# Layer 1's norm: sums, centring and squares on ScalarE instead of VectorE

### What does this kernel compute?

```python
# layer 0
h = jnp.maximum(_layernorm(x, axis=-1), 0.0)
x = x + (jnp.matmul((adj == 1), h) + h)
# layer 1
h = jnp.maximum(_layernorm(x, axis=-1), 0.0)
wh = h @ weight_w
e = (wh @ a_src)[:, None] + (wh @ a_dst)[None, :]
e = jax.nn.leaky_relu(e, negative_slope=0.01)
attention = jax.nn.softmax(jnp.where(adj > 0, e, -1e9), axis=1)
x = x + (attention @ wh + bias)
# _layernorm: (x - mean) / sqrt(var + 1e-5)
```

### Which lines change?

ScalarE gets `norm` at r = 2 in turns 1 to 15: four row sums by Copy with an accumulated output, the mean, four centrings by Identity with a bias per row, four squares with an accumulated output, the variance, and the square root that it had. VectorE loses `centre` there, and does `scale` at r = 4 instead of 3. The projection is copied out by ScalarE at r = 6 in three operations; VectorE keeps the minimum (`limit`). The columns `s_col` and `d_col` now lie interleaved in one tile. The last turn's `take_wh` and the norm of the last superblock stay on VectorE, with `s` and `d` copied out in one operation.

```diff
--- before.py
+++ after.py
@@ -91,8 +91,8 @@
         ident = sb("ident", [P, P], F32)
         ones = sb("ones", [P, P], F32)
         pack4 = sb("pack4", [P, W4], BF16)
-        s_col = sb("s_col", [P, T], F32)
-        d_col = sb("d_col", [P, T], F32)
+        sd = sb("sd", [P, T, 2], F32)
+        s_col, d_col = sd[:, :, 0], sd[:, :, 1]
         w_cat = sb("w_cat", [D, D + 2], F32)
         wh_mean = sb("wh_mean", [P, D], F32)
         bias_b = sb("bias_b", [P, D], F32)
@@ -314,6 +314,7 @@
             sem("pair_masks"))
         pair_done, pair_copied = sem("pair_done"), sem("pair_copied")
         pair_stored = [sem("pair_stored0"), sem("pair_stored1")]
+        limit_ready, act_chain = sem("limit_ready"), sem("act_chain")
         scaled, high_ready, high_taken, mid_ready = (
             sem("scaled"), sem("high_ready"), sem("high_taken"), sem("mid_ready"))
         partial_chain, partial_ready = sem("partial_chain"), sem("partial_ready")
@@ -563,15 +564,21 @@
                     nc.vector.scalar_tensor_tensor(out=h1, in0=h1, scalar=0.0, in1=over_d(inv),
                                                    op0=ALU.max, op1=ALU.mult).then_inc(h1_ready, 1)
 
+                got = psum[:, 6, 0:SUP * (D + 2)].rearrange("p (k n) -> p k n", k=SUP)
+
+                def limit(sup):
+
+                    dve.wait_ge(projected, done(sup + 1))
+                    dve.wait_ge(exp_ready, done(sup))
+                    nc.vector.tensor_scalar(d4, got[:, :, D + 1], SAFE, None, ALU.min).then_inc(limit_ready, 1)
+
                 def take_wh(sup):
 
                     dve.wait_ge(projected, done(sup + 1))
                     dve.wait_ge(g_built, done(sup))
                     dve.wait_ge(wh_stored, sup * 16 + 16)
-                    got = psum[:, 6, 0:SUP * (D + 2)].rearrange("p (k n) -> p k n", k=SUP)
                     nc.vector.tensor_copy(wh[:, :, 0:D], got[:, :, 0:D])
-                    nc.vector.tensor_copy(s_col[:, bass.ds(sup * SUP, SUP)], got[:, :, D])
-                    nc.vector.tensor_copy(d_col[:, bass.ds(sup * SUP, SUP)], got[:, :, D + 1])
+                    nc.vector.tensor_copy(sd[:, sup * SUP:sup * SUP + SUP, :], got[:, :, D:D + 2])
                     nc.vector.tensor_copy(small[:, 5, :], got[:, :, D])
                     nc.vector.tensor_scalar(d4, got[:, :, D + 1], SAFE, None, ALU.min).then_inc(wh_copied, 1)
 
@@ -581,7 +588,7 @@
                 clamp(0, 0)
                 for stage, k in ((2, 0), (1, 1), (2, 1)):
                     norm_early(stage, k)
-                LINKS = NB + 4 + 5
+                LINKS = NB + 5
                 count = [0]
 
                 def body(turn, pair=None):
@@ -612,12 +619,12 @@
                             add_parts(turn, r // 2 - 1)
                         if first(turn):
                             pass
-                        elif r == 2:
-                            centre(turn - 1)
-                        elif r == 3:
+                        elif r == 4:
                             scale(turn - 1)
+                        elif r == 6 and last_turn(turn):
+                            take_wh(turn - 1)
                         elif r == 6:
-                            take_wh(turn - 1)
+                            limit(turn - 1)
                         for j in range(2 if pair is not None else 0):
                             if r == SPREAD_AT[j]:
                                 spread_pair(pair, j)
@@ -892,9 +899,44 @@
                     act.wait_ge(x1_ready, sup + 1)
                     act.dma_start(x1_sups[sup], x1_sup).then_inc(x1_stored, 16)
 
-                def root(sup):
-                    act.wait_ge(var_ready, sup + 1)
+                def root():
+                    act.wait_ge(var_ready, 1)
                     nc.scalar.activation(small[:, 1, :], small[:, 2, :], ACT.Sqrt).then_inc(dev_ready, 1)
+
+                def norm(sup):
+
+                    LN = 4
+                    act.wait_ge(turned, done(sup))
+                    for b in range(SUP):
+                        last = nc.scalar.activation(square[:, b, :], x1_sup[:, b, :], ACT.Copy,
+                                                    accum_out=small[:, 0, b:b + 1])
+                    last.then_inc(act_chain, 1)
+                    act.wait_ge(act_chain, sup * LN + 1)
+                    nc.scalar.activation(small[:, 6, :], small[:, 0, :], ACT.Copy, scale=-1.0 / D).then_inc(act_chain, 1)
+                    act.wait_ge(act_chain, sup * LN + 2)
+                    for b in range(SUP):
+                        last = nc.scalar.activation(h1[:, b, :], x1_sup[:, b, :], ACT.Identity, bias=small[:, 6, b:b + 1])
+                    last.then_inc(centred, 1)
+                    act.wait_ge(centred, done(sup + 1))
+                    for b in range(SUP):
+                        last = nc.scalar.activation(square[:, b, :], h1[:, b, :], ACT.Square,
+                                                    accum_out=small[:, 7, b:b + 1])
+                    last.then_inc(act_chain, 1)
+                    act.wait_ge(act_chain, sup * LN + 3)
+                    nc.scalar.activation(small[:, 2, :], small[:, 7, :], ACT.Copy, scale=1.0 / D, bias=EPS
+                                         ).then_inc(act_chain, 1)
+                    act.wait_ge(act_chain, sup * LN + 4)
+                    nc.scalar.activation(small[:, 1, :], small[:, 2, :], ACT.Sqrt).then_inc(dev_ready, 1)
+
+                def take_wh(sup):
+
+                    act.wait_ge(limit_ready, sup + 1)
+                    act.wait_ge(g_built, done(sup))
+                    act.wait_ge(wh_stored, sup * 16 + 16)
+                    got = psum[:, 6, 0:SUP * (D + 2)].rearrange("p (k n) -> p k n", k=SUP)
+                    nc.scalar.activation(wh[:, :, 0:D], got[:, :, 0:D], ACT.Copy)
+                    nc.scalar.activation(sd[:, bass.ds(sup * SUP, SUP), :], got[:, :, D:D + 2], ACT.Copy)
+                    nc.scalar.activation(small[:, 5, :], got[:, :, D], ACT.Copy).then_inc(wh_copied, 1)
 
                 def copy_turned(sup):
                     act.wait_ge(turned, done(sup + 1))
@@ -977,10 +1019,11 @@
                         if r == 2:
                             store_x1(sup)
                             act.dma_start(x_sup, x_sups[turn]).then_inc(x_landed, 16)
-                            root(sup)
+                            norm(sup)
                         elif r == 4:
                             copy_turned(sup)
                         elif r == 6 and not last_turn(turn):
+                            take_wh(sup)
                             take_exps(sup)
                         elif r == 7 and not last_turn(turn):
                             cast_high(sup)
@@ -1020,7 +1063,7 @@
 
                 turns(act, body, early=first_signs, load=lambda: take_cols(0))
                 store_x1(NS - 1)
-                root(NS - 1)
+                root()
                 copy_s(NS - 2)
                 signs(act, 0, 0, 4, 1)
                 take_exps(NS - 2)
```

### Where does the old version spend its time?

One profiled execution on the slowest core, in us unless ns is written; L12 is line 12 of the kernel. 1 busy time (PEld: TensorE's weight loads), 2 busy tenths in 40 slices (PEclk: granted clock), 3 DMA queues, 4 the chain that ended last, 5 costly groups with the idle time before them and its releaser, 6 DMA issues. The chain is left out here.

```text
span 1351.5 us, 42845 instructions
## 1 busy us (share of the span) xinstructions
PE 1225.8 (91%) x16749; PEld 1202.3 (89%) x16749; DVE 1136.4 (84%) x2447; ACT 864.6 (64%) x1607; POOL 161.1 (12%) x139
## 2 busy tenths in 40 slices
PE   0787878799999999999999998999999999999997
PEld 0677778799899988998998898999999999999997
DVE  6788888899999999999999658888888877677766
ACT  5523222545454545545554888999999999899892
POOL 3101110210011001100110313111111110000000
PEclk9989989899999999999999999999999999999999
DMA  9899999999999999999997011111111110000000
GB/s 319 313 413 401 420 420 413 350 396 387 391 401 409 389 380 396 409 390 385 408 408 269 25 65 40 41 39 39 39 39 39 40 41 17 17 17 18 9 2 10
DMA packets 73610, 304.20 MB, mean 225 GB/s; under 512 B 23408, under 2 KB 37296, under 8 KB 40752
## 3 DMA queue, kind: packets, MB, share of 16 engines
q1 hardware_dynamic: 53632, 287.73, 54.5%
q10 hardware_dynamic: 19888, 15.20, 3.4%
HBM read 287.76 MB, written 15.14 MB: 224 GB/s over the span
## 5 line engine op out<-in xcount | busy, mean ns | idle before, releaser
L396 PE MATMUL psum<-gparts,arena 128*128 128x195 bf16 x6656 | 573.7, 248 | 11.1 <-DVE arena L380 8.5
L396 PEld LDWEIGHTS psum<-gparts,arena 128*128 128x128 fp8e4 x6656 | 571.5, 97 | 12.7 <-issue 12.1
L345 ACT ACTIVATE arena<-arena,d_col 128x512 int8<-128x512 f32 x848 | 524.5, 709 | 43.7 <-DVE arena L377 41.4
L721 PE MATMUL psum<-arena 128*128 128x192 bf16 x4096 | 381.4, 254 | 8.7 <-DVE arena L509 5.5
L721 PEld LDWEIGHTS psum<-arena 128*128 128x128 fp8e4 x4096 | 355.5, 101 | 12.4 <-issue 9.5
L496 DVE TENSOR_SCALAR arena<-arena 128x2048 fp8e4<-128x2048 int32 x246 | 309.0, 1288 | 26.3 <-DMA arena<-adj 23.8
L876 ACT ACTIVATE arena<-psum 128x512 uint16<-128x512 f32 x128 | 77.3, 606 | 300.4 <-PE psum L704 300.4
L704 PEld LDWEIGHTS psum<-pack,arena 128*128 128x128 fp8e4 x4096 | 116.3, 96 | 106.2 <-issue 105.9
L704 PE MATMUL psum<-pack,arena 128*128 128x16 bf16 x4096 | 121.6, 169 | 93.9 <-DVE arena L496 80.8
L353 DVE TENSOR_SCALAR arena<-words 128x512 uint16<-128x512 uint16 (+1 forms) x424 | 100.7, 311 | 85.9 <-PE psum L396 81.3
L377 DVE TENSOR_TENSOR arena<-arena 128x2048 uint16<-128x2048 uint16 x106 | 131.5, 1241 | 31.0 <-ACT arena L345 26.4
(11 more groups left out here) (124 smaller groups left out, 736.7 us busy)
## 6 DMA issues: line engine op xcount, KB each, us to landing
arena<-adj SPq DMA_DIRECT2D x256, 1024.0 KB, 7.9
partial_sums<-gparts ACTq DMA_DIRECT2D x44, 195.0 KB, 7.4
arena<-partial_sums SPq DMA_DIRECT2D x11, 780.0 KB, 4.4
arena<-s_row SPq DMA_DIRECT2D x16, 256.0 KB, 3.5
wh_rows<-arena ACTq DMA_DIRECT2D x16, 130.0 KB, 9.5
arena<-x ACTq DMA_DIRECT2D x16, 128.0 KB, 6.6
x_rows<-arena ACTq DMA_DIRECT2D x16, 128.0 KB, 6.7
arena<-x_rows SPq DMA_DIRECT2D x16, 128.0 KB, 3.2
```

What stands on the lines that cost most here:

```text
L345: last = nc.scalar.activation(sign[:, h % 2, k, :], s_rows[:, par, :], ACT.Sign, bias=d_col[:, t:t + 1])
L396: last = nc.tensor.matmul(psum[:, 4 * par + b, g * 3 * DE:(g + 1) * 3 * DE], m[:, slot, (h % 2) * HC + k, b * P:(b + 1) * P].bitcast(FP8), ...
L721: last = nc.tensor.matmul(psum[:, bank, 0:3 * D], m8[:, t, :], h_parts[:, tt, :, :].rearrange("p c d -> p (c d)"), start=False, stop=(tt = ...
```

### How long did it take before?

| | before |
|---|---|
| median of three runs | 1359.0 us |
| profiled execution, span | 1353.3 us, 1351.5 us |
| busy: TensorE, VectorE, ScalarE | 1225.8, 1136.4, 864.6 us |
| VectorE, copy of the projection's 128x256 out (L572), mean | 419 ns |
| VectorE, each 4-wide copy or minimum beside it (L573 to L576), mean | 152 ns |
| ScalarE, 4-wide square root (L897), mean | 205 ns |
| ScalarE, one 256-wide sign (L935), mean | 523 ns |

### Did it help?

The edit cost 1.5% of the run time.

The change made the kernel slower: 1374.92 us (median of four runs, 1374.02 to 1379.54) against 1355.76 us for the kernel before (median of four), a ratio of 1.0154 with a 95% interval of 1.0133 to 1.0176. The profiled execution took 1374.02 us, its span was 1372.1 us, 20.6 us more than before.

A forecast was written before the change was run, and what follows sets the result against it. VectorE was taken to pace the eleven turns with pairs; a 4.8 us wait less 3.0 us saved made 1.8 us a turn, about 20 us, cut to 14 for absorption: 1373 us, range 1353 to 1394.

The forecast's parts named there:

- What sets the pace: In the eleven turns with pairs, VectorE sets the pace: 47.45 of 50 us busy, beside TensorE's 46.45 and ScalarE's 23.45.
- The work that leaves VectorE: Per turn VectorE loses sums, centring and squares (2.1 us) and about 0.9 us of projection copies: 3.0 us.
- ScalarE's added work: Ahead of ScalarE's square root, twelve 64-wide operations plus waits and tiny ones: 3.5 to 5 us, say 4.3.
- The wait: VectorE could unpack stage 4 at 540.4 but the eviction ends near 545.2: a 4.8 us wait.
- The lengthening of a turn: In turns with pairs, 4.8 us waited against 3.0 saved: 1.8 us longer, times eleven about 20 us.
- The copies: Moving copies out of the projection to ScalarE saves VectorE about 0.9 us a turn.
- The discount: Part of the wait may be absorbed where transfers and TensorE set the pace: 14 us taken instead of about 20.
- the early turns: In turns 1 to 4 there are no pairs, VectorE has room and nothing changes.
- The length of a turn: A turn with pairs takes about 43 us at 392 GB/s.
- The other side: Small operations pipeline so well the eviction precedes 543 us; wait about 2 us, 1 us a turn gained, near 1348 us.

### Why was the prediction right, and where its sum was not?

**The main cause.** In each of the eight stages of a turn ScalarE copies the words that TensorE has packed out of PSUM (the eviction), and VectorE's unpacking of that stage waits for it. ScalarE runs its program in order, and the change put 3.75 us of norm ahead of eight signs (3.01 us) and of the eviction of stage 4. That eviction had had 2.8 us of slack. VectorE lost 2.6 us of work a turn (43.63 us busy before, 41.06 after) and got a wait of 3.3 us on average in its place (2.56 to 4.13), and work that it used to do ahead of that point, the scaling, now stood behind it. What shows it: with all of the change's operations kept and only that eviction moved ahead of the eight signs, the kernel took 1346.1 us instead of 1374.92, 28.8 us less. The same swap in the kernel before gave 1356.49 against 1355.69 us, nothing. (The Trainium skill, Perfetto Trace Analysis, section Tensor Engine Instruction, calls ACT and DVE strict FIFO; the traces here agree, as the eviction at 552.66 us came right behind the signs, though TensorE had ended packing its input at 546.30.)

**What sets the pace.** The prediction took VectorE for the engine that paces the turns with pairs. Right: it was busy for 384 of 400 us and waited for almost nothing, while TensorE waited 23.9 us for VectorE's clamps.

**The work that leaves VectorE.** Put at 3.0 us a turn, "33 us if all of it were gained". The size was near: VectorE's busy time fell by 2.6 us a turn, and by 39.7 us over the whole span. That it would not be gained held as well. Once the order on ScalarE was mended it was gained in part: 9.6 us under the kernel before, 0.71 us a turn. Between 300 and 700 us VectorE then waited 9.1 us for transfers of `adj` and 11.6 us for evictions, and TensorE was the busier of the two, 380 of 400 us against 369. Which of these holds back the rest was not tried.

**ScalarE's added work.** Put at 3.5 to 5 us, say 4.3. It measured 3.75 us from the first sum to the table load, so the point was 0.55 us too high. That the operations with an accumulated output would be the dearer ones did not hold: they started every 0.24 us, the centrings with a bias per row took 1.06 us for four. The unpack of stage 4 came 0.79 us later in its turn on average, where the prediction's figures give 1.4.

**The wait.** Put at 4.8 us, because VectorE would reach that unpack 3.4 us earlier. It reached it 2.5 us earlier, after waiting 0.7 us a turn for transfers of `adj`, and then waited 3.3 us for the eviction. The wait for transfers changed nothing in the turn's length, since the eviction came later still.

**The lengthening of a turn.** Put at 1.8 us; measured 2.18, 47.59 instead of 45.41 us from one turn's addition of `x` to the next. That the sum came near is two errors against each other. The delay of the unpack was put 0.6 us too high, as said. The scaling behind it was put at 1.3 us and measured 1.30. The third term was wrong: 0.9 us less for the copies, where the rest of the turn took 0.09 us more.

**The copies.** The prediction let the copies out of the projection only save 0.9 us of VectorE's time. On ScalarE they stand ahead of the exponentials, eight signs and another eviction, and there a second wait of 0.83 to 1.10 us appeared in six of nine turns. With the copies alone moved the kernel took 1359.29 us, 3.6 us more than before, instead of gaining. With the norm alone moved it took 1371.03 us, 15.3 us more, its turns took 47.53 us, and the second wait was at most 0.26 us, so that in these turns the copies neither cost nor saved more than 0.06 us on top of the norm.

**The clock.** The prediction had no term for TensorE's clock. It was granted at its lower level of 1.2 GHz for some microseconds in six of nine turns after the change and in three before. Turns at full clock grew from 45.13 to 46.67 us, by 1.54; by this comparison some 6 of the 19.6 us that nine turns lost go along with the clock. In the six turns after the change that stretch began between 0.4 us before and 2.1 us behind the end of VectorE's wait for the eviction, during which TensorE had been idle for 2.42 to 3.27 us. With the eviction moved ahead of the signs the clock stayed at full level in all nine turns. So the order on ScalarE is likely to stand behind this part as well.

**The discount.** From 20 us the prediction took off 6, as part of the wait might be absorbed by transfers and TensorE. Nothing of that kind happened in the steady turns: nine of them grew by 19.6 us in all. The step failed, but the early turns gave something back that the prediction had not foreseen either. It said that nothing changes in turns 1 to 4 and everything starts at turn 5. In fact the kernel after was 1.6 us behind at the addition of turn 4 (209.20 against 207.64 us) and 2.6 us ahead at that of turn 6 (296.97 against 299.56). In the first of these two turns the kernel before waited 3.87 us for one eviction, and the kernel after 1.35. Why was not looked into.

**Luck in the figure.** The loss was forecast at 14 us and measured 19.2 (about 21 by the ratio). That 1373 came so near to 1374.92 us is owed in good part to the median of before, 1355.76 us in the runs beside the change and 1359.0 us in those that the prediction started from.

**The length of a turn.** Put at "about 43 us" from 392 GB/s; it is 45.41 us. That rate counts all transfers, not those of `adj` alone. The sum did not use it.

**The other side.** The strongest way to a faster kernel was that small operations pipeline so well that the eviction comes before 543 us. They would have had to take less than about 2 us together; they took 3.75.

**What stays open.** What the lower clock costs was read from sorted turns and not tried by itself. It is open why the clock fell in six of the nine turns and not in the other three, which had the wait as well, and which wait or engine limits the kernel with the mended order.

### What carries over to other kernels?

When work moves from the pacing engine to an idle one, its place in the idle engine's program counts for more than that engine's busy share (23 of 50 us here). Measure the slack of the next thing behind it that the pacing engine waits for: it was 2.8 us, the moved block took 3.75, and the pacing engine, relieved of its work, came to that point 2.5 us earlier. Then issue the short operation that others wait for ahead of the long block that nobody waits for yet; that alone turned a loss of 19 us into a gain of 10.

Do the two halves of such a change one by one: here each lost by itself, 15.3 and 3.6 us, and the smaller loss was hidden under the larger.

Look at TensorE's granted clock turn by turn, not as a mean: 0.97 against 0.99 over 400 us looks like nothing, but after the change turns with the low stretch took 48.04 us and those without 46.67.

### What did the runs show of the hardware?

A ScalarE operation with an accumulated output leaves a second instruction, a read of the accumulator. For 64 elements in a row the pair starts every 0.24 us (544.91, 545.15), with means of 244 ns for the Copy and 186 ns for the read. The plain operation with a bias per row has a mean of 337 ns, and four of them took 1.06 us.

The Trainium skill, ScalarE: Activation LUTs, section What ACT_TABLE_LOAD costs, gives 186 ns plus 0.833 ns for each element without, and 280 ns plus the same with a pointer for the bias. By that the estimate for 64 elements is 239 and 333 ns, and the trace agrees with 244 and 337. It also puts a table load at 1283 ns, which is what every load here took, and adds a drain of about 1380 ns. There the measurement differs: the next function started 1.30 us after the load's start (548.40 to 549.70), and the operation ahead of it had ended at 548.38. So the measurement shows no drain on either side of the load, and by it a switch cost 1.30 us here.
